# Attention and gated feed-forward on eight cores: the last sequence's tail in one block, the bias pieces' stores together, projections ahead of the first bias rows, and another order on VectorE

## The chip, the cores and the metric

The kernel runs on the 8 cores of one Trainium2 chip. Each core holds 4 of the 32 sequences and all weights; the cores do not talk to each other. The metric is the device time in microseconds of the slowest core; the figure of a kernel is the median of its runs.

## The reference, cut to what matters

```python
# x: (32, 256, 128); 16 heads of 8
q, k, v = split(x @ w_qkv + b_qkv)
s = q k^T / sqrt(8) + rpe_bias(256)          # bias: a small MLP of sign(i-j)*log1p(|i-j|), per head
y = softmax(s) v @ w_out + b_out
x = layernorm(x + y)
prev = x shifted by one token (zero first)
xr, xk = mu_r*x + (1-mu_r)*prev, mu_k*x + (1-mu_k)*prev
out = sigmoid(xr W_r^T) * (relu(xk W_k^T)**2 W_v^T)
x = layernorm(x + out)
```

## The kernel before

All order is written by hand: each engine has a list of calls, which it runs in that order, and semaphores tie the lists together. An engine that waits holds up everything behind it in its own list. The work of a core has three stretches.

**The start.** The bias depends only on the distance between two tokens, so a table of 16 heads by 512 distances is made once, split into three bf16 pieces (`table_pieces`, VectorE), stored to DRAM (`store_piece`) and read back by SyncE as shifted rows, the windows (`load_windows`, 13 loads). Meanwhile TensorE projects q and k (`project_qk`) and v (`project_v`, two sequences at once). `keep_clock` is a matmul of zeros whose result nobody reads.

**The middle.** A sequence b has 4 rounds j, each of 4 heads. For a round TensorE writes the bias into the two score tiles (`bias(b, 2j)`, `bias(b, 2j+1)`, 16 matmuls, L1040), adds q k^T (`scores`, L1053), and ScalarE takes two exponentials of 1024 columns, one for each tile (`exp`, L534). A score tile can take its next bias only when its exponential is over. `values` (L1068) multiplies the exponentials with v one or two rounds later, and carries the softmax's sums along. For the first two sequences `pick_rows` (TensorE) and `copy_rows` (ScalarE) lay q and k out by head; for the last two it is done by stores and loads through DRAM (`store_parts`, `load_rows`). Both need the projection's result in two parts: `high_parts` (ScalarE, L522), then `low_parts` (VectorE, L714).

**What stands behind a sequence g** is woven into the rounds of the next ones: `num_copy` (ScalarE), `attention_rows` (TensorE, transposes), `normalise` (VectorE, L748 and L750), `transpose_o` (TensorE, L1094), `oT_copy` (ScalarE, L547), `project_o` (TensorE, L1102), `add_residual` and `stats1` (VectorE, L786 to L766), `root` (GpSimd, L470), `apply1` (VectorE, L772), `transpose_x1` (L1108), `x1T_copy` (ScalarE, L556), `keys` and `gates` (TensorE), `key_squares` and `tanh` (ScalarE), `mixed` (TensorE, L1142), `gate`, `stats2` (VectorE), `root`, `negate2` (VectorE) and `apply2` (ScalarE, L565; for the last sequence VectorE), and the store. For sequences 0 and 1 VectorE mixes the tokens before the projections (`difference`, `mix_tokens`); for 2 and 3 TensorE does it with two weights. The banks of PSUM that these steps use come from `behind(g)`. The last sequence, g = 3, is taken as two halves of 128 tokens, each with its own steps and its own store: `tiles_of`, `queries`, `done` and `stores` hold this rule.

Around the place that the change touches in the middle, the lists read, in calls:

```python
# TensorE                 # ScalarE                  # VectorE
scores(1, 2)              exp(1, 4); exp(1, 5)       v_heads(2)
project_qk(3)             high_parts(3)              out_bias()
transpose_o(0)            oT_copy(0)                 low_parts(3)
values(1, 1)              exp(1, 6); exp(1, 7)       normalise(0)
```

Of the kernel before, what the change touches and what calls it, by code (L numbers as in the profile page):

```python
# [13 lines left out]
P = 128  # L14
B_ALL, T, C = 32, 256, 128
B = B_ALL // CORES
# [3 lines left out]
NT = T // P  # L20
# [28 lines left out]
def program(nc, x_tok, xT_in, first_weights, pick_in, weights, rel_weights, bh_in, out_tok):  # L49
# [6 lines left out]
    with ctx:  # L56
# [220 lines left out]
        def done(g, h=0):  # L277

            return g + 1 + (h if g == B - 1 else g >= B)

        def tiles_of(g, h):

            return range(h, h + 1) if g == B - 1 else range(NT)

        def queries(g, h):
            return slice(h * P, (h + 1) * P) if g == B - 1 else slice(0, T)

        def stores(i, g):

            return sum(NT if n == B - 1 else 1 for n in range(i, g, 2))  # L290
# [29 lines left out]
        def _(sp):  # L320
# [45 lines left out]
            store_piece(1)  # L366
            load_windows(0, 0, 2, 0)
            store_piece(2)
# [14 lines left out]
            store(3, 0)  # L383
            store(3, 1)
# [20 lines left out]
        def _(pool):  # L405
# [71 lines left out]
            difference(0)  # L477
            root(0, 1)
            root(1, 0)
            difference(1)  # L480
            root(1, 1)
            root(2, 0)
            root(3, 0, 0)
            root(3, 0, 1)
            root(2, 1)
            root(3, 1, 0)
            root(3, 1, 1)
# [8 lines left out]
        def _(act):  # L496
# [89 lines left out]
            copy_rows(0, 1)  # L586
            exp(0, 0)
            exp(0, 1)
            copy_rows(0, 2)
            high_parts(2)  # L590
# [17 lines left out]
            exp(1, 5)  # L608
            high_parts(3)
            oT_copy(0)  # L610
# [9 lines left out]
            tanh(0)  # L620
            exp(2, 4)
            exp(2, 5)
            oT_copy(1)
            exp(2, 6)
            exp(2, 7)
            apply2(0)
# [7 lines left out]
            tanh(1)  # L634
            exp(3, 4)
            exp(3, 5)
            oT_copy(2)
            exp(3, 6)
            exp(3, 7)
            x1T_copy(2)  # L640
            num_copy(3, 0)
            num_copy(3, 1)
            key_squares(2)
            oT_copy(3, 0)
            tanh(2)
            oT_copy(3, 1)
            apply2(1)
            x1T_copy(3, 0)
            key_squares(3, 0)
            x1T_copy(3, 1)  # L650
            tanh(3, 0)
            key_squares(3, 1)
            tanh(3, 1)
# [20 lines left out]
        def _(dve):  # L674
# [184 lines left out]
            out_bias()  # L859
            low_parts(3)  # L860
            normalise(0)
# [4 lines left out]
            normalise(1)  # L866
            gate(0)
            stats2(0)
            add_residual(1)
            stats1(1)  # L870
            negate2(0)
            apply1(1)
# [10 lines left out]
            add_residual(3, 0)  # L883
            stats1(3, 0)
            add_residual(3, 1)
            check_low()
            apply1(3, 0)
            stats1(3, 1)
            check_both()
            apply1(3, 1)  # L890
            check_all()
            gate(2)
            stats2(2)
            gate(3, 0)
            negate2(2)
            judge()
            stats2(3, 0)
            gate(3, 1)
            apply2(3, 0)
            stats2(3, 1)  # L900
            apply2(3, 1)
# [53 lines left out]
        def _(pe):  # L955
# [129 lines left out]
            def transpose_o(g, h=0):  # L1085
                pe.wait_ge(o_ready, done(g, h))
                if g == 0:

                    pe.wait_ge(rows_ready, SPREAD * NQ)
                elif g != B - 1:  # L1090

                    pe.wait_ge(th_ready, done(g) - 1)
# [66 lines left out]
            keep_clock(bank[0])  # L1159
            pick_rows(0, 0)  # L1160
            pick_rows(0, 1)
            keep_clock(bank[0])
            bias(0, 0)
            bias(0, 1)
            scores(0, 0)
            project_qk(2)
            project_v(0)
# [32 lines left out]
            project_qk(3)  # L1200
            transpose_o(0)
            values(1, 1)
            bias(1, 6)
# [15 lines left out]
            gates(0)  # L1219
# [4 lines left out]
            mixed(0)  # L1224
            values(2, 1)
            bias(2, 6)
            bias(2, 7)
            scores(2, 3)
            project_o(1)
            values(2, 2)  # L1230
# [11 lines left out]
            gates(1)  # L1242
# [4 lines left out]
            mixed(1)  # L1247
            values(3, 1)
            bias(3, 6)
            bias(3, 7)  # L1250
            scores(3, 3)
            project_o(2)
            values(3, 2)
            transpose_x1(2)
            values(3, 3)
            attention_rows(3, 0)
            attention_rows(3, 1)
            keys(2)
            transpose_o(3, 0)
            gates(2)  # L1260
            project_o(3, 0)
            transpose_o(3, 1)
            project_o(3, 1)
            mixed(2)
            transpose_x1(3, 0)
            keys(3, 0)
            gates(3, 0)
            transpose_x1(3, 1)
            mixed(3, 0)
            keys(3, 1)  # L1270
            gates(3, 1)
            count()
            mixed(3, 1)
# [89 lines left out]
```

## Time and profile before

| | us |
|---|---|
| median of 3 runs (lowest, highest) | 99.49 (98.47, 99.81) |
| the profiled execution's own time | 98.11 |
| its span on the slowest core, core 4 | 96.3 |
| spans of the other cores | 94.9 to 96.3 |
| busy on core 4: TensorE, ScalarE, VectorE, GpSimd | 78.4, 55.2, 31.8, 18.5 |

The span runs from the first to the last instruction of a core; the 1.8 us between it and the execution's time lie around the program. The page of the profile shows core 4 unless another core is named. TensorE is busy for 81% of the span, and its granted clock is a mean 0.917 of full speed on core 4 and 0.919 to 0.937 on the others.

### The profile page before, as it was taken

How to read it: one execution, taken by the hardware profiler on the slowest of the kernel's cores; microseconds unless marked ns; L12 is line 12 of the kernel's file. 1: busy time of each engine (PE TensorE's matmuls, PEld its weight loads, DVE VectorE, ACT ScalarE, POOL GpSimd, SP SyncE). 2: the span in 40 equal slices, each digit the busy share in tenths (PEclk: the TensorE clock that was granted, in tenths of full speed). 3: DMA queues.
4: the chain of work that ended last, by engine and by line, in shares of the span. 5: the costliest groups of instructions: out<-in, count | busy, mean ns of one | idle time of the engine just before them, and what ended most of it. 6: DMA issues, size and time to landing. Idle time of an engine off the chain costs nothing.

```text
span 96.3 us, 2125 instructions; the slowest of 8 cores (94.9 to 96.3 us)
## 1 busy us (share of the span) xinstructions
PE 78.4 (81%) x836; PEld 45.3 (47%) x836; DVE 31.8 (33%) x133; ACT 55.2 (57%) x93; POOL 18.5 (19%) x59
## 2 busy tenths in 40 slices
PE   6999849999999994299999999999999459768000
PEld 3478418635656652144542665544565128446000
DVE  4261600560031000600520606531525614578820
ACT  6833618688658869011609858888866534625300
POOL 5708900000004600000020200222002200122220
PEclk9999999999999999655579999999999999999755
DMA  0783458979194000095840000010000000010120
GB/s 8 142 212 103 121 123 229 213 288 327 28 287 135 6 0 7 6 358 94 256 157 3 7 0 3 7 57 1 0 7 0 0 0 0 0 54 0 60 62 10
DMA packets 6406, 8.12 MB, mean 84 GB/s; under 512 B 984, under 2 KB 5144, under 8 KB 6392
## 3 DMA queue, kind: packets, MB, share of 16 engines
q1 hardware_dynamic: 6392, 7.94, 29.1%
q8 instruction: 8, 0.13, 0.5%
q14 instruction: 6, 0.05, 0.2%
HBM read 5.22 MB, written 2.72 MB: 82 GB/s over the span
## 4 chain that ended last, share of the span: by engine, by line
PE 57%; ACT 12%; DVE 10%; DMA 7%; issue 6%; POOL 3%; POOLq 1%; SPq 0%; DVEq 0%; ACTq 0%
PE score L1040 16%; PE bank L1068 13%; PE score L1053 8%; ACT p_all L534 7%; DMA pieces_dram<-pieces 5%; POOL rstd L470 3%; PE bank L1003 3%; PE bank L1102 3%; DMA win<-pieces_dram 2%; PE bank L1014 2%; PE bank L1081 2%; DVE st L757 2%; PE bank L1094 1%; DVE x L772 1%; ACT L499 1%
## 5 line engine op out<-in xcount | busy, mean ns | idle before, releaser
L534 ACT ACTIVATE p_all<-score 128x1024 f32<-128x1024 f32 x32 | 31.0, 1021 | 18.2 <-PE score L1053 18.1
L1040 PE MATMUL score<-win,three 96*32 96x512 bf16 x256 | 19.3, 409 | 2.1 <-DMA win<-pieces_dram 1.4
L1068 PE MATMUL bank<-p_all,v_aug 128*32 128x256 f32 x256 | 18.9, 416 | 0.0
L470 POOL TENSOR_TENSOR rstd<-var,neghalf 128x2 f32<-128x2 f32 (+1 forms) x10 | 6.4, 637 | 44.4 <-DVE var L766 44.4
L1040 PEld LDWEIGHTS score<-win,three 96*32 96x32 bf16 x256 | 6.4, 102 | 11.3 <-issue 4.1
L1068 PEld LDWEIGHTS bank<-p_all,v_aug 128*32 128x32 f32 x256 | 7.0, 115 | 5.8 <-issue 1.9
L1053 PEld LDWEIGHTS score<-qk_rows 32*128 32x128 f32 x128 | 5.0, 190 | 7.4 <-issue 5.3
L1053 PE MATMUL score<-qk_rows 32*128 32x256 f32 x128 | 8.4, 338 | 0.0
L455 POOL TENSOR_TENSOR xb<-x_all,bo_row 128x256 f32<-128x256 f32 x4 | 2.8, 739 | 17.9 <-DVE bo_row L740 17.9
L714 DVE SCALAR_TENSOR_TENSOR q_parts<-bank,w_first,q_parts 128x256 fp32r<-128x256 f32 x3 | 1.4, 483 | 11.8 <-ACT k_parts L522 11.8
L527 ACT ACTIVATE qk_rows<-bank 128x512 fp32r<-128x512 f32 x8 | 4.7, 601 | 1.1 <-PE bank L1003 1.1
L725 DVE COPY v_aug<-bank 128x128 f32<-128x128 f32 x8 | 1.8, 282 | 10.6 <-PE bank L1014 10.6
L1094 PE MATMUL bank<-ident,o_out 128*128 128x128 f32 x7 | 1.8, 339 | 3.3 <-DVE o_out L750 3.3
L962 PE MATMUL score<-const-float32-0.0 128*128 128x256 f32 x10 | 4.5, 536 | 0.0
L802 DVE SCALAR_TENSOR_TENSOR xT<-xT,w_all,x1T 128x256 f32<-128x256 f32 x4 | 1.8, 480 | 7.4 <-POOL xT L464 7.4
L989 PE MATMUL bank<-xT,w_first 128*128 128x256 f32 x12 | 4.2, 481 | 0.0
L435 POOL MEMSET v_aug<- 128x1024 f32 x4 | 3.6, 956 | 2.4 <-DVE pieces L704 2.4
L786 DVE TENSOR_TENSOR x<-bank,xb 128x256 f32<-128x256 f32 x3 | 1.3, 424 | 8.3 <-PE bank L1102 8.3
L958 PE MATMUL score<-const-float32-0.0 128*128 128x512 f32 (+1 forms) x4 | 2.9, 880 | 0.8 <-PEq L1357 0.8
L772 DVE TENSOR_SCALAR x<-x,mv,rstd 128x128 f32<-128x128 f32 x8 | 2.5, 344 | 3.1 <-POOL rstd L470 3.1
L1003 PE MATMUL bank<-q_parts,pick 32*128 32x256 f32 x16 | 3.2, 306 | 0.1
L809 DVE SCALAR_TENSOR_TENSOR u<-th,bank 128x256 f32<-128x256 f32 x3 | 1.3, 418 | 5.9 <-PE bank L1142 5.9
(139 smaller groups left out, 109.8 us busy)
## 6 DMA issues: line engine op xcount, KB each, us to landing
win<-pieces_dram SPq DMA_DIRECT2D x11, 126.0 KB, 3.7
q_parts_dram<-q_parts SPq DMA_DIRECT2D x2, 512.0 KB, 4.1
k_parts_dram<-k_parts SPq DMA_DIRECT2D x4, 256.0 KB, 4.1
qk_rows<-q_parts_dram SPq DMA_DIRECT2D x2, 512.0 KB, 5.2
qk_rows<-k_parts_dram SPq DMA_DIRECT2D x2, 512.0 KB, 5.8
x_all<-x_tok SPq DMA_DIRECT2D x1, 512.0 KB, 5.8
xT<-xT_in SPq DMA_DIRECT2D x1, 384.0 KB, 5.8
out<-x SPq DMA_DIRECT2D x3, 128.0 KB, 1.8
```

What stands on the lines that cost most here:

```text
L435: pool.memset(v_aug[b][:], 0.0).then_inc(fills_made, 1)
L470: pool.tensor_tensor(rstd[i][g % 2][:, us], var[i][g % 2][:, us], neghalf[:, us], ALU.pow).then_inc(rstd_ready[i], 1)
L527: nc.scalar.activation(qk_rows[b][:, :, j, :].bitcast(FP32R), pick_bank[j % 2][:].rearrange("p (c t) -> p c t", c=2), ACT.Copy).then_inc(r ...
L534: nc.scalar.activation(p_pair(b, p).rearrange("p h a t -> p (h a t)"), score[p % 2][:], ACT.Exp).then_inc(exp_ready, 1)
L772: a = nc.vector.tensor_scalar(to[:, u, :], tile[:, u, :], mv[i][g % 2][:, u, 0:1], rstd[i][g % 2][:, u:u + 1], ALU.subtract, ALU.mult)
L958: nc.tensor.matmul(bank[0][:, 0:columns], zeros[:, 0:P], zeros[:, 0:columns], start=True, stop=True)
L962: nc.tensor.matmul(free[:, 0:T], zeros[:, 0:P], zeros[:, 0:T], start=True, stop=True)
L989: m = nc.tensor.matmul(qk_bank[b][:, c * T:(c + 1) * T], wqkv[:, c * C:(c + 1) * C], xT[:, b, :], start=True, stop=True)
L1003: m = nc.tensor.matmul(pick_bank[j % 2][:, c * T:(c + 1) * T], pick[r:r + QH * DH, c, part, :], parts[c][b][r:r + QH * DH, part, :], start ...
L1040: nc.tensor.matmul(score[e][q * SHIFTS:(q + 1) * SHIFTS, h * NT * T:(h + 1) * NT * T], three[:, :], window(2 * p + h, q), start=True, stop ...
L1053: m = nc.tensor.matmul(score[e][:, (h * NT + a) * T:(h * NT + a + 1) * T], qk_rows[b][r:r + ROWS, 1, j, a * P:(a + 1) * P].bitcast(FP32R), ...
L1068: m = nc.tensor.matmul(value_bank[g * VC:(g + 1) * VC, c * T:(c + 1) * T], v_aug[b][:, a, j * QH + g, :], p_all[b % 2][:, j * QH + g, a, : ...
```

## The change

Five things are changed, all in the order of the lists and in what a step covers:

- The last sequence is taken in one block of 256 tokens, as the others are. Its steps, semaphore counts and banks follow, and it has one store of 128 KB in place of two of 64 KB.
- SyncE issues the third piece's store straight behind the second, ahead of the first load of windows.
- TensorE projects q and k of sequence 2 and the v of sequences 0 and 1 ahead of the first bias rows, where a `keep_clock` and idle time stood; they stood behind the first scores. Both `keep_clock` calls now stand right ahead of the bias. ScalarE's `high_parts(2)` moves up ahead of the first exponential.
- In sequence 1's third round TensorE's `transpose_o(0)` and `values(1, 1)` come ahead of `project_qk(3)`, ScalarE's `oT_copy(0)` ahead of `high_parts(3)`, and VectorE's `normalise(0)` ahead of `low_parts(3)`.
- `gates` of sequences 0 and 1 go one round later and `mixed` behind the next `project_o`; `gates` writes another bank, so it waits for the next sequence's `normalise`, and `project_o` for the last `tanh`. VectorE takes a sequence's `add_residual` and `stats1` ahead of the `gate` of the one before; ScalarE's `apply2(0)` moves behind `key_squares(1)`. At the end `values(3, 3)` no longer stands behind `transpose_x1(2)`.

```diff
@@ banks and blocks
             if g == B - 1:
-                return (bank[1], bank[3], bank[0], bank[3]) if h == 0 else (bank[2], bank[4], bank[1], bank[4])
-            return bank[5], bank[6], bank[7], bank[6]
+                return bank[1], bank[3], bank[0], bank[2]
+            return bank[5], bank[6], bank[7], bank[5]
...
-            return range(h, h + 1) if g == B - 1 else range(NT)
+            return range(NT)
...
-            return sum(NT if n == B - 1 else 1 for n in range(i, g, 2))
+            return len(range(i, g, 2))
@@ SyncE
             store_piece(0)
             store_piece(1)
+            store_piece(2)
             load_windows(0, 0, 2, 0)
-            store_piece(2)
...
-            store(3, 0)
-            store(3, 1)
+            store(3)
@@ VectorE
+            normalise(0)
             low_parts(3)
-            normalise(0)
...
             normalise(2)
-            gate(1)
-            stats2(1)
             add_residual(2)
             stats1(2)
+            gate(1)
+            apply1(2)
+            stats2(1)
             negate2(1)
-            apply1(2)
-            normalise(3, 0)
-            normalise(3, 1)
...
+            normalise(3)
+            add_residual(3)
+            stats1(3)
@@ ScalarE
+            oT_copy(0)
             high_parts(3)
-            oT_copy(0)
...
             key_squares(1)
-            tanh(1)
+            apply2(0)
@@ TensorE
             def project_o(g, h=0):
                 pe.wait_ge(oT_ready, done(g, h))
+                if g and g != B - 1:
+
+                    pe.wait_ge(th_ready, done(g) - 1)
...
             def gates(g, h=0):
+                if g < 2:
+
+                    pe.wait_ge(o_ready, done(g + 1))
```

The order in TensorE's list at the start. Ahead of the first bias rows (`win,three`) stand the projections (`xT,w_first` q and k, `w_first,xT` v), the picking of rows (`pick`) and matmuls of zeros. Before:

```order
L989 MATMUL score<-xT,w_first 128x256 x2
L962 MATMUL score<-const-float32-0.0 128x256
L1003 MATMUL bank<-q_parts,pick 128x256 x2
...
L962 MATMUL score<-const-float32-0.0 128x256
L1040 MATMUL score<-win,three 32x512 x16
L1053 MATMUL score<-qk_rows 128x256 x8
L989 MATMUL bank<-xT,w_first 128x256 x2
L1014 MATMUL bank<-w_first,xT 128x128 x4
```

And after:

```order
L974 MATMUL score<-xT,w_first 128x256 x2
L974 MATMUL bank<-xT,w_first 128x256 x2
L988 MATMUL bank<-q_parts,pick 128x256 x2
...
L999 MATMUL bank<-w_first,xT 128x128 x4
L947 MATMUL score<-const-float32-0.0 128x256 x2
L1025 MATMUL score<-win,three 32x512 x16
L1038 MATMUL score<-qk_rows 128x256 x8
```

Two projections have moved from behind the first scores to ahead of the first bias rows.

TensorE's list around the third and fourth round of sequence 1, where `ident,o_out` is `transpose_o(0)`, `xT,w_first` is `project_qk(3)` and `p_all,v_aug` is `values`. Before:

```order
L1053 MATMUL score<-qk_rows 128x256 x8
L989 MATMUL bank<-xT,w_first 128x256 x2
L1094 MATMUL bank<-ident,o_out 128x128 x2
L1068 MATMUL bank<-p_all,v_aug 32x256 x8
L1040 MATMUL score<-win,three 32x512 x16
```

And after:

```order
L1038 MATMUL score<-qk_rows 128x256 x8
L1076 MATMUL bank<-ident,o_out 128x128 x2
L1053 MATMUL bank<-p_all,v_aug 32x256 x8
L974 MATMUL bank<-xT,w_first 128x256 x2
L1025 MATMUL score<-win,three 32x512 x16
```

The projection has gone behind the transposes and the values. VectorE's list at the same place, where `q_parts` and `k_parts` are `low_parts(3)` and `rsum` and `o_out` are `normalise(0)`. Before:

```order
L740 TENSOR_TENSOR bo_row<-bank,w_all 128x128
L714 SCALAR_TENSOR_TENSOR q_parts<-bank,w_first,q_parts 128x2x128
L714 SCALAR_TENSOR_TENSOR k_parts<-bank,w_first,k_parts 128x256
L748 RECIPROCAL rsum<-bank 128x32
L750 TENSOR_TENSOR o_out<-bank,rsum 128x256
```

And after:

```order
L732 TENSOR_TENSOR bo_row<-bank,w_all 128x128
L740 RECIPROCAL rsum<-bank 128x32
L742 TENSOR_TENSOR o_out<-bank,rsum 128x256
L706 SCALAR_TENSOR_TENSOR q_parts<-bank,w_first,q_parts 128x2x128
L706 SCALAR_TENSOR_TENSOR k_parts<-bank,w_first,k_parts 128x256
```

The normalisation no longer stands behind the parts of sequence 3. VectorE's list at the end after the change, from the second sequence's last statistics to the last sequence's `stats1` (`st_1<-s` to `shift_1` is `stats2(1)` and `negate2(1)`; `rsum` and `o_out` are `normalise(3)`):

```order
L749 BN_STATS st_1<-s 128x6 x2
L753 MEMSET waited 128x1
L755 BN_AGGR mv_1<-st_1 128x2 x2
L758 TENSOR_SCALAR var_1<-mv_1 128x2
L818 SCALAR_TENSOR_TENSOR shift_1<-mv_1,rstd_1 128x2
L740 RECIPROCAL rsum<-score 128x32
L742 TENSOR_TENSOR o_out<-score,rsum 128x256
L778 TENSOR_TENSOR x<-score,xb 128x256
```

The last sequence's steps are whole blocks, and `normalise(3)` stands right behind `negate2(1)`.

## Rows read from the trace of the kernel before

**Rows 1.** The page: TensorE's granted clock in tenths, 40 slices of the span.

```profile
PEclk9999999999999999655579999999999999999755
```

**Rows 2.** Timeline of the start: start us, us, engine, line, operation, idle before.

```profile
6.40 1.21 SPq L347 DMA_DIRECT2D pieces_dram<-pieces  x2
...
8.97 0.52 SPq L347 DMA_DIRECT2D pieces_dram<-pieces  x1
...
9.54 6.61 SPq L352 DMA_DIRECT2D win<-pieces_dram  x12
...
13.30 1.14 PE L1040 MATMUL score<-win,three 96*32 96x512 bf16 x16 [1.43 <-DMA win<-pieces_dram]
...
14.81 1.13 PE L989 MATMUL bank<-xT,w_first 128*128 128x256 f32 x4
...
16.77 0.50 PE L1003 MATMUL bank<-q_parts,pick 32*128 32x256 f32 x2
```

**Rows 3.** The chain of work that ended last, at the start: start us, us, what.

```profile
11.21 2.05 DMA win<-pieces_dram
```

**Rows 4.** Timeline of ScalarE: pairs of exponentials, seven of the sixteen.

```profile
14.92 1.94 ACT L534 ACTIVATE p_all<-score 128x1024 f32<-128x1024 f32 x2 [2.60 <-PE score L1053]
...
18.95 1.94 ACT L534 ACTIVATE p_all<-score 128x1024 f32<-128x1024 f32 x2
...
36.10 1.94 ACT L534 ACTIVATE p_all<-score 128x1024 f32<-128x1024 f32 x2 [0.93 <-PE score L1053]
...
45.48 1.94 ACT L534 ACTIVATE p_all<-score 128x1024 f32<-128x1024 f32 x2 [3.92 <-PE score L1053]
...
50.41 1.94 ACT L534 ACTIVATE p_all<-score 128x1024 f32<-128x1024 f32 x2 [3.00 <-PE score L1053]
...
53.49 1.94 ACT L534 ACTIVATE p_all<-score 128x1024 f32<-128x1024 f32 x2 [0.37 <-PE score L1053]
...
74.04 1.94 ACT L534 ACTIVATE p_all<-score 128x1024 f32<-128x1024 f32 x2 [0.91 <-PE score L1053]
```

**Rows 5.** Timeline of the long gap between two pairs of exponentials.

```profile
38.80 0.48 DVE L714 SCALAR_TENSOR_TENSOR q_parts<-bank,w_first,q_parts 128x256 fp32r<-128x256 f32 x1 [8.73 <-ACT k_parts L522]
...
39.59 0.34 DVE L748 RECIPROCAL rsum<-bank 128x32 f32<-128x32 f32 x1
...
40.45 0.69 PE L1094 MATMUL bank<-ident,o_out 128*128 128x128 f32 x2 [3.33 <-DVE o_out L750]
...
41.17 0.38 ACT L547 ACTIVATE oT<-bank 128x256 f32<-128x256 f32 x1 [2.41 <-PE bank L1094]
```

**Rows 6.** Timeline: gates(0) and the bias behind it.

```profile
55.51 0.61 PE L1133 MATMUL bank<-w_all,xT 128*128 128x128 f32 x4
...
56.04 1.05 PE L1040 MATMUL score<-win,three 96*32 96x512 bf16 x16
```

**Rows 7.** Timeline of the end, core 4.

```profile
71.09 0.61 PE L1142 MATMUL bank<-w_all,ksq 128*128 128x128 f32 x4
...
73.70 0.69 POOL L470 TENSOR_TENSOR rstd<-var,neghalf 128x2 f32<-128x2 f32 x1 [6.55 <-DVE var L766]
...
74.68 0.42 DVE L786 TENSOR_TENSOR x<-bank,xb 128x256 f32<-128x256 f32 x1 [1.05 <-PE bank L1102]
...
77.57 0.44 PE L1108 MATMUL bank<-ident,x 128*128 128x128 f32 x2 [1.93 <-DVE x L772]
...
78.05 0.39 ACT L556 ACTIVATE x1T<-bank 128x256 f32<-128x256 f32 x1 [2.07 <-PE bank L1108]
...
80.06 0.60 PE L1126 MATMUL bank<-x1T,w_cur 128*128 128x256 f32 x2
...
81.71 0.39 PE L1136 MATMUL bank<-w_prev,x1T 128*128 128x128 f32 x2
...
92.39 0.34 DVE L772 TENSOR_SCALAR x<-s,mv,rstd 128x128 f32<-128x128 f32 x1 [0.73 <-POOL rstd L470]
```

**Rows 8.** Core 5, two us: length, TensorE busy (records), granted clock, DMA share.

```profile
78.00:80.00 2.00, 2.00 (x7) 0.50 0.00 0
```

More of the change, by code:

```diff
@@ L477, in _ @@
             difference(0)
+            root(1, 0)
             root(0, 1)
[L479 removed]
             difference(1)
+            root(2, 0)
             root(1, 1)
[L482 to L484 removed]
+            root(3, 0)
             root(2, 1)
[L486 to L487 removed]
+            root(3, 1)
             pool.wait_ge(verdict_ready, 1)
@@ L586, in _ @@
             copy_rows(0, 1)
+            high_parts(2)
             exp(0, 0)
@@ L623, in _ @@
             oT_copy(1)
+            tanh(0)
             exp(2, 6)
             exp(2, 7)
-            apply2(0)
             exp(3, 0)
@@ L866, in _ @@
             normalise(1)
+            add_residual(1)
+            stats1(1)
             gate(0)
             stats2(0)
-            add_residual(1)
-            stats1(1)
+            apply1(1)
             negate2(0)
-            apply1(1)
             mix_tokens(1)
             normalise(2)
-            gate(1)
-            stats2(1)
             add_residual(2)
             stats1(2)
+            gate(1)
+            apply1(2)
+            stats2(1)
             negate2(1)
-            apply1(2)
-            normalise(3, 0)
-            normalise(3, 1)
-            add_residual(3, 0)
-            stats1(3, 0)
-            add_residual(3, 1)
+            normalise(3)
+            add_residual(3)
+            stats1(3)
             check_low()
-            apply1(3, 0)
-            stats1(3, 1)
+            apply1(3)
             check_both()
-            apply1(3, 1)
-            check_all()
             gate(2)
             stats2(2)
-            gate(3, 0)
+            check_all()
+            gate(3)
+            stats2(3)
             negate2(2)
             judge()
[L897 to L901, printed above, removed]
+            apply2(3)
             dve.wait_ge(verdict_ready, 1)
@@ L1158, in _ @@
             project_qk(1)
-            keep_clock(bank[0])
+            project_qk(2)
             pick_rows(0, 0)
             pick_rows(0, 1)
+            project_v(0)
             keep_clock(bank[0])
+            keep_clock(bank[1])
             bias(0, 0)
@@ L1199, in _ @@
             scores(1, 2)
-            project_qk(3)
             transpose_o(0)
             values(1, 1)
+            project_qk(3)
             bias(1, 6)
@@ L1223, in _ @@
             transpose_o(1)
-            mixed(0)
             values(2, 1)
+            gates(0)
             bias(2, 6)
@@ L1229, in _ @@
             project_o(1)
+            mixed(0)
             values(2, 2)
@@ L1246, in _ @@
             transpose_o(2)
-            mixed(1)
             values(3, 1)
+            gates(1)
             bias(3, 6)
@@ L1252, in _ @@
             project_o(2)
+            mixed(1)
             values(3, 2)
+            values(3, 3)
+            attention_rows(3)
             transpose_x1(2)
-            values(3, 3)
-            attention_rows(3, 0)
-            attention_rows(3, 1)
+            transpose_o(3)
+            project_o(3)
             keys(2)
-            transpose_o(3, 0)
             gates(2)
-            project_o(3, 0)
-            transpose_o(3, 1)
-            project_o(3, 1)
+            transpose_x1(3)
             mixed(2)
[L1265 to L1271, printed above, removed]
+            keys(3)
+            gates(3)
+            mixed(3)
             count()
-            mixed(3, 1)
             pe.wait_ge(verdict_ready, 1)
```

28 lines of the change are left out of this document (8 added, 20 removed).

## The prediction

> **What bounds the kernel now.** I read the page's clock line first, then the chain of work that ended last, then ScalarE's timeline, since every round of every sequence ends in a pair of exponentials and the distances between pairs show where time goes. The chain belongs mostly to TensorE, with short pieces of ScalarE. The clock line shows one dip in the middle and one at the very end [rows 1].
>
> The pairs of exponentials begin at 50.41 and 53.49 us where nothing is odd, a distance of 3.08 [rows 4]. That is near the least a round can take as it is built: 1.94 for the pair, and then the second score tile's bias and the scores, which can't start earlier. Two distances stand out. From 36.10 to 45.48 it is 9.38, and from there to 50.41 it is 4.93 [rows 4]. Of this, TensorE stood for 3.33 us in front of `transpose_o(0)`. VectorE's `normalise(0)` started only at 39.59, behind the two instructions of `low_parts(3)`, which had waited for ScalarE's `high_parts(3)`, which comes behind two exponentials [rows 5]. Behind that idle time the granted clock is at 1.2 GHz, half of its 2.4, for about four slices, which is some 10 us [rows 1]. So one wait that a hand-written order makes costs the wait and then a stretch at half clock.
>
> At the start the first bias rows begin at 13.30, after 1.43 us of waiting for windows [rows 2]. The third piece's store goes out at 8.97, behind a load that itself waited for the first store, and the load that it releases runs from 11.21 for 2.05 [rows 2, 3]. The first distance between pairs is 4.03, because TensorE has 1.96 us of projections (14.81 to 16.77) behind the first scores [rows 2, 4].
>
> At the end the last pair starts at 74.04, and VectorE's last instruction ends at 92.73, which is 18.69 later [rows 4, 7]. I call the start of this pair S. In that stretch TensorE idles 1.93 in front of `transpose_x1(2)`, with `values(3, 3)` queued behind it [rows 7].
>
> **The start.** The third store can go out right behind the first two, whose two issues take 1.21 from 6.40, so at about 7.6 in place of 8.97. Its data land about as far behind it as before (8.97 to 11.21, 2.2), at 9.9, and the windows with them at 12.0 to 12.7 [rows 2, 3]. TensorE now brings 1.96 us of projections there. It was free at 11.87 (13.30 less 1.43), idled a little before that as well, and both zero matmuls stay, so it gets to the bias at about 13.3 [rows 2]. One wait is exchanged for work of the same length. I take 0 for the first pair's start; the bounds are 0.3 earlier and 0.3 later. The gain comes a round later: the distance 4.03 goes to about 3.1, since ScalarE then sets it. **-0.9**. The windows of the next heads are issued earlier by the same 1.3, and `high_parts(2)` falls into ScalarE's 2.60 of waiting before the first pair [rows 4], so both are free. If that cover were gone it would cost the 0.8 of its two instructions.
>
> **The long gap.** `normalise(0)` needs `attention_rows(0)`, which TensorE runs a whole round earlier, and takes 0.8 (39.59 to the transposes at 40.45), so `transpose_o(0)` finds its input ready at about 36 [rows 5]. What is late next? `project_qk(3)` stands behind `values(1, 1)`, and ScalarE wants it after the pair of 36.10 and the new `oT_copy(0)`, 2.2 later, about when it is there. TensorE's work in this round is that of a plain round plus the projection, half of 1.96. The distance lies between 3.08, where ScalarE alone sets it, and 4.06, with the projection wholly on top. I take 3.8, near the upper end, since TensorE is nearly full in a plain round. 9.38 to 3.8: **-5.6**. The next round has no clock dip in front of it: 4.93 to 3.1, **-1.8**. `low_parts(3)`, its stores and its loads then end about 5 us ahead of their user, the first scores of sequence 3.
>
> **Gates and mixed.** Taking the four matmuls of `gates` out of a round that TensorE bounds saves 0.53 (55.51 to 56.04) [rows 6]. The round that gets them is at ScalarE's pace, and pays 0.1. `mixed` goes into another such round and costs up to its own time, 0.61 [rows 7]; I take 0.4. In sequence 3 the saving is 0.25 only, since `apply2(0)` now stands before a pair of exponentials. Twice around: -0.53 + 0.1 + 0.4 - 0.25 + 0.1, about **-0.2**, with bounds of -1.0 and +0.8. The new waits: `gates` waits for the next `normalise`, with `values` and the rest of TensorE's list behind it, but that is over more than a microsecond before. `transpose_x1(1)` may wait 0.3, since `gate(0)` and `stats2(0)` now stand ahead of `apply1(1)` on VectorE, and the round's slack takes that.
>
> These four give -8.5, so S goes from 74.04 to about 65.5.
>
> **The tail, from S.** `project_o(2)` ends as before, and `add_residual(2)` starts at S + 0.64 (74.68) [rows 7]. `stats1(2)` and `root` bring `apply1(2)` to S + 2.9 and its end to S + 3.5; `gate(1)` fits in under `root`. Then `stats2(1)` and its `root` stand ahead of `negate2(1)`, and that ahead of `normalise(3)`: by the same durations 1.0 and 0.7 more, and 0.2. TensorE's side is earlier (`values(3, 3)` at S + 2, ScalarE's copy and the transposes by S + 4.5), so **VectorE's order, not TensorE, releases the last block**, at S + 5.3. From there, in whole blocks:
> - `normalise` to the end of `oT_copy`: 39.59 to 41.55, 1.96 [rows 5]; `project_o` 0.75: S + 8.0.
> - `add_residual` to `transpose_x1`: 74.68 to 77.57, 2.89; transposes and copy to 78.44, 0.87 [rows 7]: S + 11.8.
> - `keys` and `gates`: 80.06 to about 81.93, 1.87 [rows 7]: S + 13.7.
> - `mixed`, `gate`, `stats2`, `root`: 71.09 to 74.39, 3.30 [rows 7]: S + 17.0. `apply2`, two instructions, 0.65: S + 17.65.
>
> Before it was S + 18.69: **-1.0**. The overlap of two halves is given up, and the 1.93 in front of `transpose_x1(2)` and most of the waits between halves go with it. The last store carries 128 KB, and `store(2)` now comes just ahead of it in SyncE's list, since `negate2(2)` moved behind `stats2(3)`: **+0.3**. Bounds of the tail: -2.0 if TensorE's side is what counts, +1.0 if each step of the block waits for the one before with nothing under it.
>
> **Sum.** -0.9 - 5.6 - 1.8 - 0.2 - 1.0 + 0.3 = -9.2. From 98.11, the profiled execution's own time, that is 88.9, with the clock at full speed throughout. It won't be so on all eight cores: TensorE's idle spots in the new tail (0.7 before the copy, 1.3 before `transpose_o(3)`, 1.2 before `transpose_x1(3)`) are shorter than the 1.93 of before but closer together, and one core of eight, core 5, shows 1.2 GHz in the tail of before, behind idle time of this kind [rows 8]. The slowest core sets the time. I add 0.8: 89.7. The median of the runs shown, 99.49, lies 1.4 above the profiled execution; I carry 1.0 of it, since part of that scatter should come from the stretch at half clock. **Forecast: 90.7.**
>
> **Rivals.**
> - **The clock drops in the tail of the slowest core, at full price.** A round at half clock took 4.93 in place of 3.08, so 1.85 for 3.08 us of full work [rows 4]; in the tail `attention_rows(3)` to `project_o(3)` or `keys(3)` to `mixed(3)` would be hit, 2 to 3 us in all: 91.5 to 93.5. For it: eight cores, each with three idle spots. Against it: on core 4 the clock held from 76 to 89 with idle of 1.93 in it [rows 1, 7]. By a rule of the Trainium skill (TensorE: Matmul & The Clock Gate, Part 4: PE-mode transpose) transposes don't count as busy time for the clock in the way that other matmuls do, and they are a good part of TensorE's work between S + 3 and S + 7; by it this rival is likelier, and its time is the same.
> - **The gap is refilled in part.** `project_qk(3)` is late for `high_parts(3)`, or the loads of windows or rows take a wait in the now shorter stretch. Each such wait that ends in idle time of TensorE brings its own dip, 1 to 2 us of wait and 1.85 of clock: 93.5 to 97. Against it are the margins above, of 1 us and more.
> - **More is gained.** The dip of before cost other cores something at the start too, and the tail may go by TensorE's side: 87.5 to 89.
> - **Slower than before.** One mechanism: TensorE's idle spots in the one-block tail put the clock at 1.2 GHz from S on, and the same happens in the middle because the removed wait comes back at `transpose_x1(0)`, whose input hangs on an order of VectorE in which `low_parts(3)` now stands ahead of `add_residual(0)`. The middle would then keep its 7.4 of excess, and the tail, with some 8 us of TensorE's work doubled, would turn -0.7 into +7: 98.11 + 7 - 1.1, about 104. It decides from a wait of about 2 us there, and `low_parts(3)` would have to be late by as much, where I see it ready 0.3 early and a late one costing only its lateness.
> - The change doesn't do what it says: the order of the lists shows that it does, so no chance is kept for it.
>
> **How the numbers follow.** Chances: the forecast with its own range of 89 to 91.7, 0.50; clock in the tail 0.24; refilled in part 0.12; more gained 0.11; slower 0.03. The range of 87.9 to 94.2 takes in the first two, most of the fourth and the edge of the third, and leaves out less than 2 in 10. Faster by over 2% (below 97.5), which is about what a measurement of this kernel can tell from no change, holds all but the last and a small part of the third: 0.95. Within 2%: 0.02. Slower: 0.03.
>
> **What would show it.** In the trace after: no idle of TensorE above 1 us between 14 and 65; the distance behind the seventh pair under 4.1; the clock line without a dip in the middle; the first bias still at 13.3 with no wait for windows above 0.5; first distance 3.1; S at 65 to 66; `normalise(3)` starting right behind `negate2(1)` at S + 5.3; VectorE's last end at S + 17 to 18.5. The prediction is wrong if a new idle time of TensorE of over 1.5 us appears in the middle, or if the tail from S is longer than before.

## Result, and the profile after

The changed kernel takes 91.57 us (median of 4 runs, 91.2 to 91.7), the kernel before 99.65 (98.47 to 101.42). The ratio is 0.9245, with a 95% interval of 0.9152 to 0.9338: faster by 8 us. The profiled execution took 91.2, its slowest core (core 5) has a span of 89.1, the others 87.6 to 88.6. In some runs of the later series the cores of one die, or a single core, ran at a lower clock than the others, which raises the medians; so kernels are compared below by their lowest runs and by the spans of cores in the profiled executions, without core 1 of gap_and_start and core 6 of after_again.

The page of the kernel after: busy time, and TensorE's granted clock in 40 slices, now of 2.2 us each. Against [rows 1] the broad dip in the middle is gone. Two small ones stand at 18 to 22 and at 72 to 77 us.

```profile
span 89.1 us, 2092 instructions; the slowest of 8 cores (87.6 to 89.1 us)
PE 76.5 (86%) x832; PEld 44.5 (50%) x832; DVE 30.4 (34%) x124; ACT 54.3 (61%) x87; POOL 17.7 (20%) x57
PEclk9999999965999999999999999999999995899995
```

ScalarE's timeline, core 5, the pairs of exponentials that answer to [rows 4], with one more:

```profile
14.71 1.94 ACT L531 ACTIVATE p_all<-score 128x1024 f32<-128x1024 f32 x2 [1.57 <-PE score L1038]
...
17.89 1.94 ACT L531 ACTIVATE p_all<-score 128x1024 f32<-128x1024 f32 x2 [0.74 <-PE score L1038]
...
22.30 1.94 ACT L531 ACTIVATE p_all<-score 128x1024 f32<-128x1024 f32 x2 [1.98 <-PE score L1038]
...
36.28 1.94 ACT L531 ACTIVATE p_all<-score 128x1024 f32<-128x1024 f32 x2 [0.94 <-PE score L1038]
...
40.13 1.94 ACT L531 ACTIVATE p_all<-score 128x1024 f32<-128x1024 f32 x2 [0.57 <-PE score L1038]
...
43.21 1.94 ACT L531 ACTIVATE p_all<-score 128x1024 f32<-128x1024 f32 x2 [1.14 <-PE score L1038]
...
66.89 1.94 ACT L531 ACTIVATE p_all<-score 128x1024 f32<-128x1024 f32 x2 [0.87 <-PE score L1038]
```

The first distance is 3.18 in place of 4.03, the one behind the seventh pair 3.85 in place of 9.38, the next 3.08 in place of 4.93. S is 66.89. The second distance is longer than before: 4.41, where 3.17 was usual.

The place of the old wait, in the timeline of core 5, against [rows 5]:

```profile
33.98 0.36 DVE L740 RECIPROCAL rsum<-bank 128x32 f32<-128x32 f32 x1 [3.74 <-PE bank L1066]
34.37 0.42 DVE L742 TENSOR_TENSOR o_out<-bank,rsum 128x256 f32<-128x256 f32 x1
...
36.18 0.44 PE L1076 MATMUL bank<-ident,o_out 128*128 128x128 f32 x2
...
39.59 0.48 DVE L706 SCALAR_TENSOR_TENSOR q_parts<-bank,w_first,q_parts 128x256 fp32r<-128x256 f32 x1 [4.79 <-ACT k_parts L519]
```

`normalise(0)` is over at 34.8, the transposes start at 36.18 without idle time, and `low_parts(3)` comes at 39.59, when nobody waits for it.

The tail, same timeline, against [rows 7]:

```profile
72.06 0.16 DVE L818 SCALAR_TENSOR_TENSOR shift<-mv,rstd 128x2 f32<-128x2 f32 x1 [0.80 <-POOL rstd L469]
72.13 0.35 DVE L740 RECIPROCAL rsum<-score 128x32 f32<-128x32 f32 x1
...
73.00 0.64 PE L1076 MATMUL score<-ident,o_out 128*128 128x128 f32 x2 [1.46 <-DVE o_out L742]
...
74.11 1.22 PE L1087 MATMUL score<-w_all,oT 128*128 128x128 f32 x4 [0.47 <-ACT oT L544]
...
84.75 0.60 DVE L764 TENSOR_SCALAR x<-s,mv,rstd 128x128 f32<-128x128 f32 x2 [0.75 <-POOL rstd L469]
```

`normalise(3)` starts behind `negate2(1)` at S + 5.24. TensorE idles 1.46 for it, and `project_o(3)` takes 1.22 where it takes 0.71 at full clock. VectorE ends at 85.35, S + 18.46.

TensorE on core 5 in two-microsecond windows (length, busy, records, granted clock, DMA share, GB/s): a clock of 0.50 is 1.2 GHz, 1.00 is 2.4.

```profile
16.00:18.00 2.00, 1.70 (x27) 1.00 0.78 188
18.00:20.00 2.00, 2.00 (x23) 0.62 0.96 346
20.00:22.00 2.00, 2.00 (x24) 0.52 1.04 344
22.00:24.00 2.00, 2.00 (x36) 1.00 0.21 72
...
72.00:74.00 2.00, 0.64 (x2) 0.78 0.00 0
74.00:76.00 2.00, 1.89 (x7) 0.50 0.00 0
```

The longer second distance is a stretch at half clock. Ahead of it TensorE had idled 0.73 and 0.30 us, in front of the second round's two biases, which wait for the exponentials:

```profile
15.88 0.61 PE L1025 MATMUL score<-win,three 96*32 96x512 bf16 x8 [0.73 <-ACT p_all L531]
...
16.80 0.61 PE L1025 MATMUL score<-win,three 96*32 96x512 bf16 x8 [0.30 <-ACT p_all L531]
```

Every core shows half clock in the tail, and cores 1 and 5 the early stretch as well. The two idle times are there on all eight cores.

### The profile page after: what moved, and what is told of

It reads as the page before. It is cut to its first block, busy times and chain, and to the rows that moved or that the text cites. A ratio compares the mean times of both kernels' runs of the same rounds, so it can differ in the third digit from the quotient of the medians.

```text
span 89.1 us, 2092 instructions; the slowest of 8 cores (87.6 to 89.1 us)
## 1 busy us (share of the span) xinstructions
PE 76.5 (86%) x832; PEld 44.5 (50%) x832; DVE 30.4 (34%) x124; ACT 54.3 (61%) x87; POOL 17.7 (20%) x57
## 4 chain that ended last, share of the span: by engine, by line
PE 67%; DVE 14%; ACT 9%; issue 3%; POOL 2%; DVEq 0%; ACTq 0%
PE score L1025 16%; PE bank L1053 12%; PE score L1038 8%; ACT p_all L531 5%; PE bank L974 4%; PE score L947 4%; PE bank L988 3%; DVE st L749 3%; PE bank L999 2%; POOL rstd L469 2%; DVE x L764 2%; PE bank L1087 2%; PE bank L1066 2%; DVE mv L755 2%; DVE x L778 1%
## 5 line engine op out<-in xcount | busy, mean ns | idle before, releaser
L1025 PE MATMUL score<-win,three 96*32 96x512 bf16 x256 | 18.5, 397 | 1.4 <-ACT p_all L531 1.3
L1053 PE MATMUL bank<-p_all,v_aug 128*32 128x256 f32 x256 | 17.7, 397 | 0.0
L469 POOL TENSOR_TENSOR rstd<-var,neghalf 128x2 f32<-128x2 f32 x8 | 5.6, 698 | 40.2 <-DVE var L758 40.2
L778 DVE TENSOR_TENSOR x<-bank,xb 128x256 f32<-128x256 f32 x3 | 1.3, 424 | 11.8 <-PE bank L1087 11.8
L562 ACT ACTIVATE x<-s,shift,rstd 128x128 f32<-128x128 f32 x6 | 2.6, 483 | 2.4 <-DVE shift L818 2.4
L974 PEld LDWEIGHTS bank<-xT,w_first 128*128 128x128 f32 x12 | 2.8, 239 | 0.9 <-issue 0.4
L519 ACT ACTIVATE q_parts<-bank,w_first 128x256 fp32r<-128x256 f32 x3 | 1.4, 476 | 2.9 <-PE bank L974 2.9
L570 ACT ACTIVATE kpos<-bank 128x256 f32<-128x256 f32 x3 | 1.2, 384 | 3.4 <-PE bank L1112 2.8
```

Source lines behind the costliest of these rows:

```text
L469: pool.tensor_tensor(rstd[i][g % 2][:, us], var[i][g % 2][:, us], neghalf[:, us], ALU.pow).then_inc(rstd_ready[i], 1)
L974: m = nc.tensor.matmul(qk_bank[b][:, c * T:(c + 1) * T], wqkv[:, c * C:(c + 1) * C], xT[:, b, :], start=True, stop=True)
L1025: nc.tensor.matmul(score[e][q * SHIFTS:(q + 1) * SHIFTS, h * NT * T:(h + 1) * NT * T], three[:, :], window(2 * p + h, q), start=True, stop ...
L1053: m = nc.tensor.matmul(value_bank[g * VC:(g + 1) * VC, c * T:(c + 1) * T], v_aug[b][:, a, j * QH + g, :], p_all[b % 2][:, j * QH + g, a, : ...
```

## The experiments

The table gives for each kernel the lowest and the median of its runs, and from its profiled execution the span of the slowest core, the first and second distance between pairs of exponentials, the one behind the seventh pair, and "tail", from S to VectorE's end; ranges are over the cores.

| kernel | lowest / median us | slowest span | distances 1, 2, 7 | tail |
|---|---|---|---|---|
| before | 98.47 / 99.65 | 96.3 | 4.03 to 5.64, 3.17, 8.56 to 9.39 | 18.7, core 5 21.24 |
| after | 91.2 / 91.57 | 89.1 | 3.17, 3.17 or 4.4, 3.85 | 18.0 to 19.05 |
| gap_only | 93.68 / 96.68 | 91.9 | 4.03 to 5.30, 3.17, 3.84 | 20.0, core 3 21.26 |
| start_only | 98.27 / 100.22 | 96.5 | 3.17, 3.17 or 4.4, 8.1 to 9.38 | 18.7 |
| gap_and_start | 91.84 / 92.97 | 89.8 | 3.17, 3.17 or 4.4, 3.85 | 18.7 or 20.0 |
| after_no_gap | 97.85 / 99.22 | 95.7 | 3.17, 3.17 or 4.4, 8.1 to 9.38 | 18.3 to 19.0 |
| after_again | 91.18 / 94.38 | 89.8 | 3.17, 3.17 or 4.4, 3.85 | 17.76 to 19.0 |
| after_negate | 90.12 / 90.24 | 88.2 | 3.17, 3.17 or 4.4, 3.85 | 16.99 or 17.5 |
| after_tail_fill | 90.36 / 91.98 | 88.5 | 3.17, 3.17 or 4.4, 3.85 | 17.75 |
| after_all | 88.92 / 89.64 | 87.6 | 3.17, 3.18, 3.85 | 16.99 |
| halves_values_first | 90.27 / 90.64 | 88.6 | 3.17, 3.17 or 4.4, 3.85 | 17.97 or 18.5 |
| after_store_late | 93.16 / 94.09 | 91.0 | 3.17, 3.17 or 4.4, 3.85 | 17.75 to 19.07 |
| after_projections_late | 91.94 / 92.47 | 90.6 | 4.03 to 5.68, 3.17, 3.85 | 17.74 to 18.27 |
| after_all_again | 89.27 / 89.59 | 87.5 | 3.17, 3.18, 3.85 | 16.99 |

The kernel before ran beside each series. Beside gap_only to after_no_gap it took 99.09 to 103.98, beside after_again to after_all 99.5 to 107.25, beside halves_values_first to after_projections_late 99.98 to 105.52, and beside after_all_again 99.07 to 103.5. The lowest run of the kernel before thus lies between 98.47 and 99.98 from series to series, and small differences between kernels are read from spans and distances, not from the times.

**gap_only.** The kernel before, with

```diff
-project_qk(3); transpose_o(0); values(1, 1)      # TensorE
+transpose_o(0); values(1, 1); project_qk(3)
-high_parts(3); oT_copy(0)                        # ScalarE
+oT_copy(0); high_parts(3)
-low_parts(3); normalise(0)                       # VectorE
+normalise(0); low_parts(3)
```

> The kernel before with the long gap's order alone changed (normalise(0) ahead of low_parts(3), oT_copy(0) ahead of high_parts(3), transpose_o(0) and values(1, 1) ahead of project_qk(3)). Theory: the wait of 3.3 us and the stretch at half clock behind it are nearly the whole gain of the change, 7.0 to 7.5 us of the 8.1; expected 92 to 93, ratio 0.92 to 0.94, distance behind the seventh pair of exponentials 3.8, the next 3.1. Rival: the gap is worth half of that, and the start and the tail carry the rest; then 95 to 96.

The seventh distance falls to 3.84 and the next to 3.08 on every core, as expected, but the lowest run is 93.68, above the 92 to 93 of the theory and below the rival's 95 to 96. Part of what came back is in the tail: 20.0 on seven cores, where it was 18.7 on seven cores before. The rest is at the start: core 2, the slowest now, has a first distance of 5.30, where core 4 had 4.03 before. The idle time in front of `transpose_x1(2)` is the same 1.94; now the clock falls behind it. Core 0, timeline and windows:

```profile
70.24 0.44 PE L1108 MATMUL bank<-ident,x 128*128 128x128 f32 x2 [1.94 <-DVE x L772]
70.61 1.74 PE L1068 MATMUL bank<-p_all,v_aug 128*32 128x256 f32 x16
```

```profile
68.00:70.00 2.00, 0.30 (x8) 1.00 0.00 0
70.00:72.00 2.00, 1.76 (x18) 0.72 0.00 0
72.00:74.00 2.00, 1.51 (x9) 0.50 0.00 0
```

So the gap's order carries most of the gain, and not the 7.4 that I read on core 4: 4.4 us by span, 4.8 by lowest run, and 5.4 against the lowest run of the kernel before beside it (99.09).

**start_only.** The kernel before, with `store_piece(2)` ahead of `load_windows(0, 0, 2, 0)`, `project_qk(2)` and `project_v(0)` ahead of the bias, and `high_parts(2)` ahead of `exp(0, 0)`.

> The kernel before with the start alone changed (the third piece's store behind the second, projections and high_parts(2) ahead of the first bias rows). Theory: 0.9 us a round later, and on cores whose clock fell at the start 1.5 more; but those are not the slowest, so 0.5 to 1.5 us, ratio 0.985 to 0.995. Rival: the clock only falls elsewhere and the time is the same, 1.00.

The first distance is 3.17 on all cores, so the 0.9 is there. But cores 0, 3, 6 and 7 pay 4.4 for the second distance, and these same four are the slowest in the end, at 96.3 to 96.5; the other four end at 92.8 to 93.2. Most of that lag comes later, at the gap: there the seventh and eighth distance together are 13.3 to 14.1 on these four, and 11.8 on the others. The start's gain did not reach the slowest core, 96.5 against 96.3, which is the rival's case. The lowest run, 98.27, is 0.2 under the 98.47 of the first series and 0.8 under the 99.09 beside it, and does not decide between the two. Core 3:

```profile
17.98 1.94 ACT L534 ACTIVATE p_all<-score 128x1024 f32<-128x1024 f32 x2 [0.74 <-PE score L1053]
...
22.38 1.94 ACT L534 ACTIVATE p_all<-score 128x1024 f32<-128x1024 f32 x2 [1.97 <-PE score L1053]
```

**gap_and_start.** Both edits on the kernel before. The changed kernel differs from it only in the tail and in where gates, mixed and VectorE's steps stand.

> Both of these on the kernel before, with the tail in two halves and gates and mixed where they were. What is left to the changed kernel is the one-block tail with its new orders and gates and mixed. By my sum these give 0.2 + 0.7 us, so this kernel at 92.3 to 92.8, ratio 0.925 to 0.935. Rival: the tail's half clock on every core has eaten that, and this kernel is as fast as the changed one or faster, 91 to 91.6.

Lowest 91.84, ratio 0.9161 (0.9098 to 0.9224) against the kernel before beside it, slowest core 89.8 against 89.1. It lies between the theory's 92.3 to 92.8 and the rival's 91 to 91.6. The remainder of the change is worth some 0.6 us. From the eighth pair to S it takes 26.72 on core 0 (39.39 to 66.11), the changed kernel 26.76 on core 5 (40.13 to 66.89): moving gates and mixed brought nothing. What the remainder brings is in the tail: 18.46 on core 5 of the changed kernel against 20.0 on core 0 of this one. Half of these 1.5 us is lost again ahead of S, 0.78 later on core 5, which has the long second distance and core 0 has not.

**after_no_gap.** The changed kernel with the three lists at the gap put back.

> The changed kernel with the long gap's order undone alone. Theory: the wait comes back whole with its clock, 7 us slower than the changed kernel, 98 to 99, ratio 0.98 to 1.0. Rival: with the other orders changed the wait is cheaper than it was, 95 to 96.

97.85 and a slowest span of 95.7 against 89.1: 6.6 us back. Against the kernel before beside it the ratio is 0.981 (0.954 to 1.008), so by their times alone the two can't be told apart. The wait is there unchanged, on core 0:

```profile
39.26 0.35 DVE L740 RECIPROCAL rsum<-bank 128x32 f32<-128x32 f32 x1
...
40.12 0.69 PE L1076 MATMUL bank<-ident,o_out 128*128 128x128 f32 x2 [3.33 <-DVE o_out L742]
```

The theory holds for the slowest core; the lowest run is just under its 98 to 99. The seventh and eighth distance together are 11.8 on six cores, 13.25 on core 1 and 14.07 on core 7, against 6.93 in the changed kernel. So the same wait, with the half clock behind it, costs 4.9 on most cores and 6.3 and 7.1 on the two whose clock stayed down longer.

**after_again, after_negate, after_tail_fill, after_all.** One series on one chip. The edits of the last three to the changed kernel:

```diff
-negate2(1); normalise(3)                         # after_negate, VectorE
+normalise(3); negate2(1)
 values(3, 3)                                     # after_tail_fill, TensorE
+keep_clock(bank[0])
 attention_rows(3); transpose_x1(2)
+keep_clock(bank[4]) x3                           # x1 in after_all
 transpose_o(3)
+keep_clock(bank[4])
 project_o(3)
 scores(0, 0); pick_rows(0, 2)                    # after_all, TensorE, with all the above
+pe.wait_ge(rows_ready, 2); keep_clock(bank[7])
```

> The changed kernel once more, as the measure for the three that run beside it: 91.2 to 92.5, half clock in the tail of every core, and on one or two cores a second stretch between 16 and 22 us.

> The changed kernel with normalise(3) ahead of negate2(1) on VectorE, and nothing else. Theory: the last block is released by VectorE's order, 0.75 us late (root for sequence 1 and negate2(1)); so normalise(3) starts 0.7 earlier, right behind var, and the end comes 0.7 earlier: 90.5 to 91.5. Rival: the clock in the tail decides the rest, and as the idle time only shifts, the gain is under 0.3 or over 1.2.

> The changed kernel with five matmuls of zeros in TensorE's idle spots of the tail (one ahead of attention_rows(3), three ahead of transpose_o(3), one ahead of project_o(3)), into banks that nobody reads then. Theory: the stretch at half clock behind these spots costs 0.5 to 0.8 us in project_o(3), keys(2) and what hangs on them; with the spots filled the clock holds and the tail from the last pair of exponentials to VectorE's end goes from 18.0 or so to 17.6. Rival: the half clock costs nothing on the path, or the zeros delay it by as much; then the same within 0.2.

> The changed kernel with normalise(3) ahead of negate2(1), zeros in the tail's idle spots (one, one and one), and one matmul of zeros behind pick_rows(0, 2) in the first round, where TensorE idles 0.73 for the exponentials. If each cause is as I read it: no half clock between 16 and 22 us on any core, first ten distances as predicted, tail 16.9, 89.5 to 90.5. Rival: no gain over the changed kernel, since zeros on the path cost what the clock gives.

after_again's lowest run is 91.18, as the first time. On its core 7, whose clock held through the tail, the tail is 17.76; the others have 18.0 to 19.0. after_tail_fill has 17.75 on all eight cores. So the one-block tail is 17.75 long at full clock, and the half clock adds 0.25 on most cores and up to 1.3 where it begins early. The theory holds in kind. Its price of 0.5 to 0.8 fits the slowest core of the changed kernel, 0.7, and is too high for most.

after_negate starts `normalise(3)` at S + 4.48, and the tail is 16.99 at full clock, 0.76 less than 17.75, as expected. TensorE now waits 0.69 in front of `transpose_o(3)`, not 1.46, and on five of the eight cores the clock holds through the tail without any zeros; the other three have 17.5. So the lowest run gains more than the 0.76, 1.06 against after_again. Core 4:

```profile
66.49 1.94 ACT L531 ACTIVATE p_all<-score 128x1024 f32<-128x1024 f32 x2 [0.88 <-PE score L1038]
...
70.97 0.36 DVE L740 RECIPROCAL rsum<-score 128x32 f32<-128x32 f32 x1
...
71.84 0.44 PE L1076 MATMUL score<-ident,o_out 128*128 128x128 f32 x2 [0.69 <-DVE o_out L742]
...
82.88 0.60 DVE L764 TENSOR_SCALAR x<-s,mv,rstd 128x128 f32<-128x128 f32 x2 [0.75 <-POOL rstd L469]
```

after_all has neither stretch on any core: second distance 3.18, tail 16.99, lowest run 88.92. Core 6, four windows:

```profile
14.00:26.00 12.00, 11.16 (x151) 1.00 0.82 228
26.00:66.00 40.00, 39.80 (x539) 1.00 0.25 76
66.00:76.00 10.00, 9.02 (x82) 1.00 0.00 0
76.00:82.00 6.00, 3.74 (x24) 1.00 0.06 22
```

The matmul of zeros in the first round, with the wait for `rows_ready` ahead of it, is the only edit here that comes before the second distance. On core 6 it stands where TensorE had idled 0.73:

```profile
16.13 0.70 PE L947 MATMUL bank<-const-float32-0.0 128*128 128x256 f32 x2
16.92 0.61 PE L1025 MATMUL score<-win,three 96*32 96x512 bf16 x8
17.84 0.62 PE L1025 MATMUL score<-win,three 96*32 96x512 bf16 x8 [0.30 <-ACT p_all L531]
```

**halves_values_first.** gap_and_start with one more swap on TensorE.

```diff
-transpose_x1(2); values(3, 3)
+values(3, 3); transpose_x1(2)
```

> The kernel with gap and start changed and the tail in two halves, and one more swap: values(3, 3) ahead of transpose_x1(2), so that it no longer stands behind a wait of 1.9 us. Theory: the one-block tail itself brings nothing or costs, and the freed values(3, 3) is what shortened the tail; then this tail, from the last pair of exponentials to VectorE's end, is 17.2 to 17.8 at full clock, against 18.7 with the swap undone and 17.76 in one block. Rival: the single block is what counts, fewer instructions and fewer waits; then it stays at 18.3 to 18.7.

The tail is 17.97 at full clock, on four cores, and 18.5 with half clock late in it, on the other four. Core 5, S and VectorE's last instruction:

```profile
66.85 1.94 ACT L534 ACTIVATE p_all<-score 128x1024 f32<-128x1024 f32 x2 [0.91 <-PE score L1053]
...
84.47 0.35 DVE L772 TENSOR_SCALAR x<-s,mv,rstd 128x128 f32<-128x128 f32 x1 [0.73 <-DMA out<-x]
```

It lies just outside both ranges, nearer to the theory. At full clock gap_and_start has 18.73 and the changed kernel 17.75. Of the 0.98 between them the freed `values(3, 3)` brings 0.76. The other 0.22 is the single block together with VectorE's new order, in which the block also waits 0.76 for `root` and `negate2(1)`; no run has the one without the other. The kernel as a whole, 90.27 at its lowest and 88.6 in its slowest span, is as fast as the changed one. One block was not needed for most of the tail's gain.

**after_store_late, after_projections_late.** The changed kernel with the start's two halves undone one at a time: `store_piece(2)` behind `load_windows(0, 0, 2, 0)`; and the projections and `high_parts(2)` behind the first scores.

> The changed kernel with the third piece's store behind the first load of windows again, the projections ahead of the bias as changed. Theory: the windows land at 13.3 again, which is when TensorE is there, so the first pair of exponentials starts within 0.3 of the changed kernel's and the time is the same. Rival: the windows now come later than TensorE, first pair 0.5 or more later, and the time with it.

> The changed kernel with the projections and high_parts(2) behind the first scores again, the third store early as changed. Theory: the windows land at 12.0 to 12.7, so the first pair starts 0.7 to 1.2 earlier than in the changed kernel, and the first distance is 4.03 again, plus what a fallen clock adds; end to end the same within 0.3 at full clock. Rival: the windows land no earlier, and the kernel is 0.9 slower.

TensorE's first bias, on one core of each:

```profile
14.29 1.12 PE L1025 MATMUL score<-win,three 96*32 96x512 bf16 x16 [0.47 <-DMA win<-pieces_dram]
```

```profile
13.73 1.31 PE L1025 MATMUL score<-win,three 96*32 96x512 bf16 x16 [3.11 <-DMA win<-pieces_dram]
```

With the store late, four of eight cores wait for the windows again (0.22 to 1.65 us, first bias at 13.6 to 14.7), the first pair starts 0.5 later in the mean of the cores (15.48 against 14.96), and the lowest run is 93.16 against 91.18: the rival has it, the early store is needed. Not all of these 2 us are the store's. Of the 1.9 between the slowest spans 1.2 is the later first pair, and 0.6 is half clock in core 3's tail, 19.07. With the projections late, all eight cores wait, 0.68 to 3.11, and the first bias starts at 12.7 to 13.7. So in this run the windows land there, and not at 12.0 to 12.7 as I had it. The first pair does not start earlier for it (14.82 in the mean against 14.96), and here too the rival has it. The first distance is 4.03 again on five cores and 5.0 to 5.7 on the three whose clock fell behind the wait; its runs are 91.94 to 92.73, where the changed kernel's first four were 91.2 to 91.7.

**after_all_again.**

> The kernel with all three repairs once more in five rounds, for an interval against the kernel before: 89 to 90, ratio 0.89 to 0.905, no stretch at half clock between the first pair of exponentials and the end of the tail, and a tail of 16.99 from the last pair to VectorE's end on each core that keeps the clock. Rival: on another chip the clock falls again somewhere and the gain over the changed kernel is lost, ratio 0.92.

89.59 (89.27 to 89.79, 6 runs), the kernel before 101.11 beside it, lowest 99.07; by the lowest runs the ratio is 0.90, as expected. Its slowest core is at 87.5 against 89.1, its tail 16.99 on all eight, and no second distance is above 3.18. It is faster than both kernels: 1.9 and 2.3 us by lowest run than the changed one (89.27 and 88.92 against 91.18), 9.5 or more than the one before.

## Why the prediction was right, point by point

It forecast 90.7 in a range of 87.9 to 94.2; 91.57 was measured. Against its own sum, 89.7 for the profiled execution with the clock's 0.8 in it, the profile shows 91.2. That the forecast is off by 0.9 and not by 1.5 is luck: it carried 1.0 from the profiled execution to the median, where 0.4 was measured.

- **The start: right in time, wrong in a part.** TensorE comes to the bias at 13.19 on core 5, as summed, and the first pair is at 14.71. The landing of the windows was put at 12.0 to 12.7; it varies more than that. after_projections_late shows 12.7 to 13.7, and in the changed kernel core 1 starts the bias at 11.79 without a wait. No core of the changed kernel waits for windows, but three of the seven of after_again do, 0.23 to 1.42 us. So the projections cover the landing on most cores, with less room than I thought.
- **The first distance: right**, 3.17 on every core, -0.86.
- **The gap: right**, 3.85 for 3.8 and 3.08 for 3.1 on core 4's scale. What the prediction did not see is that cores 4 and 6 were the two dear ones there, with 7.4 and 7.6 above the new distances; the other six regained 4.7 to 4.9. In the profiled execution of the kernel before every core has half clock behind the gap and pays for more of it there or in one other place: five at the first distance (5.3 to 5.6), cores 4 and 6 at the gap, core 5 in the tail (21.24). The spans of all eight lie within 1.4 us.
- **Mis-sized: the clock in the middle.** The sum had no stretch at half clock between the first pair and S. There is one on cores 1 and 5, in the second distance, 1.24 dear, and core 5 is the slowest. S is 66.89 where I had 65.5. The idle times in front of it, 0.73 and 0.30, come from the change itself: with the projections gone from that round, TensorE waits for the exponentials. My list of what would show in the trace asked for idle time above 1 us, and so passed this by; there is none above 0.74 between the first pair and S on any core, so the rival of a refilled gap did not come. start_only shows the same stretch without the rest of the change, after_all and after_all_again remove it with one matmul of zeros.
- **Gates and mixed: nothing**, 0.04 for the -0.2 that I gave. The savings are about as summed, 0.45 and 0.35 for 0.53 and 0.25 (gap_and_start's distances of 4.08 and 4.07 become 3.63 and 3.72). The rounds that take the work in are dearer: 0.30, 0.31 and 0.21, where the sum had 0.1, 0.4 and 0.1.
- **The tail: right in mechanism and size.** 17.75 at full clock against 17.65, released by VectorE's order at S + 5.24 against S + 5.3. after_negate confirms that release by taking 0.76 away. As to why it is shorter than before, the prediction took the block as a whole, the 1.93 with `values(3, 3)` queued behind it and the waits between the halves in one; the swap that frees `values(3, 3)` is three quarters of it.
- **The clock in the tail** I gave as a rival at full price, 2 to 3 us, at 0.24, with 0.8 in the sum. It fell on every core, at 0.25 on six, 0.7 on core 5 and 1.3 on core 1. So it is commoner and cheaper than the rival, and 0.8 was about its size on the slowest core. By the Trainium skill (TensorE: Matmul & The Clock Gate, Part 4: PE-mode transpose) a transpose does not count as busy time in the way that other matmuls do. The tail agrees as far as it goes, since the clock fell on all cores behind a stretch of transposes and waits and held when zeros were put between them. But with the same transposes and a wait of 0.69 in place of 1.46 (after_negate) it held on five of eight cores, and no run here put other matmuls in the transposes' place with the waits unchanged, so it isn't shown that they are the cause.
- **The stores at the end**: from VectorE's end to the end of the span 3.75 (89.1 less 85.35), before 3.57, so +0.2 for +0.3.
- **Around the span and to the median**: 2.1 and 0.4 us, where I had 1.8 and 1.0.

The misses of S (1.4) and the tail (0.8), less the 0.8 allowed, and the 0.3 around the span make up the 1.5 between 89.7 and 91.2 to within 0.2.

## What to carry to other kernels

Look for the step whose input is made on an engine behind work that nobody needs yet; moving three calls there was worth more than everything else in this change, and the price of such a wait includes the half clock that may follow it. When work is moved out of a round to fill a wait, look at what the round that lost it will wait for, and fill that too: one matmul of zeros in the right place took 1.2 us away from each core whose clock had fallen there. Look at all eight cores before pricing a wait: the slowest one may be the one on which the clock fell just there. When a tail gets shorter after several edits, undo them singly: here a swap of two calls gave three quarters of what was put down to the merged block.

## What the runs showed of the hardware

- Idle times of TensorE that are each under 1 us can stand ahead of a stretch at 1.2 GHz: 0.73 and 0.30, with TensorE busy before and between them, on cores 1 and 5 of the changed kernel. The stretch added 1.24. The six other cores have the same idle times and kept their clock. What goes with it is when the idle times come. Take the nine profiled executions above with the projections moved and no zeros in that round, 70 cores in all: of the 23 cores whose first pair starts by 14.81 the clock fell on 22, of the 47 that start later on 5. With the zeros (after_all, after_all_again) it fell on none of 16, six of which start by 14.81. Why the time matters is not shown.
- The same idle time in the same place brings the clock down in one kernel and not in another. With the gap's wait removed, the unchanged 1.94 in front of `transpose_x1(2)` was followed by half clock on all eight cores of gap_only, where in the kernel before it was so on one of eight; the tail went from 18.7 to 20.0. A gain read at one place can so be given back at another that was not touched. Why the cores fall together there I did not settle.
- The same wait of 3.33 us cost 4.7 to 4.9 us on six cores of one execution and 7.4 and 7.6 on the two others, where the clock stayed low for longer: from 37 to 52 us the granted clock is 0.66 in the mean on cores 4 and 6 of the kernel before and 0.89 on the other six.
